# Layer 1's attention outputs: copied unscaled by ScalarE, multiplied by GpSimd

## What was changed

In layer 1 VectorE makes only the reciprocals, now in two buffers by turns. ScalarE copies the unscaled outputs from PSUM to `o_sb` after step 11, and GpSimd multiplies them by the reciprocals in place, at the end of its iteration of a group. `norm_done`, on which TensorE waits before it writes bank 7 again, is now signalled by ScalarE's copy. VectorE waits for the multiply of two groups back before it writes a reciprocal, and for those of a batch before it uses the batch in the gate. Layer 0 is unchanged.

```diff
--- before.py
+++ after.py
@@ -213,7 +213,7 @@
         mlo = sb("mlo", [G * TB, NG, P], BF16)
         dump = sb("dump", [P, 4, TB * P], BF16)
         oc = xT
-        rec = sb("rec", [P, TB, G])
+        rec = sb("rec", [P, 2, TB, G])
         oT = xns0[:, :, :].rearrange("p a c -> p (a c)"), xe[:, :, :, :].rearrange("p a n d -> p (a n d)")
 
         small = sb("small", [P, 8, 2 * NT])
@@ -252,10 +252,10 @@
                 v_saved lg_saved rec_ready sh_psum sh_h sh_y sh_saved
                 masked routed counts_ready gate_exp zeroed scattered
                 ld0 ld1 ld2 ld3 min0 min1 min2 min3 s_ready s_used mT_ready mh_ready ml_ready st_ready exp_done pv_done
-                o_copied oT_done norm_done v_ready
+                o_copied oT_done norm_done o_scaled v_ready
                 wu0 wu1 wd0 wd1 xe0 xe1 xeT_psum xeT_ready h_psum hb_ready h_ready mm2_done ye_ready yo0 yo1 gathered
                 oT2_psum oT2_ready s_psum z_part z_ready tanh_ready gate_ready sg_ready x_ready""".split()
-            unused = ("z_part sh_psum sh_h sh_y sh_saved gate_exp", "masked xn2_ready rope_q0 rope_q1 oT2_psum oT2_ready s_psum")
+            unused = ("o_scaled z_part sh_psum sh_h sh_y sh_saved gate_exp", "masked xn2_ready rope_q0 rope_q1 oT2_psum oT2_ready s_psum")
             S.append({n: sem(f"{n}_{L}") for n in names if n not in unused[L].split() and n not in LOADS})
 
             S[L].update(LOADS)
@@ -529,6 +529,13 @@
                         for i in range(k * 2 // slots, (k + 1) * 2 // slots):
                             open_gate((u - OPEN[0]) * 2 + i)
 
+                def scale_o(b, g):
+                    t = NG * b + g
+                    pool.wait_ge(s["norm_done"], t + 1)
+                    part = o_sb[:, bass.ds(b * TB, TB), g * G * DH:(g + 1) * G * DH].rearrange("p q (h d) -> p q h d", h=G)
+                    pool.tensor_tensor(part, part, rec[:, t % 2, :, :].unsqueeze(3).broadcast_to([P, TB, G, DH]), ALU.mult
+                                       ).then_inc(s["o_scaled"], 1)
+
                 def v_slot(b, g):
                     if not isinstance(b, int) or b:
                         wait_apart(pool, s["pv_done"], SUMMED[L] * (4 * b + g - 4) + SUMMED[L], passed_dve)
@@ -545,6 +552,11 @@
                             keep_causal(b, g)
                         else:
                             beside(NG * b + g, 0, 1)
+                            t = NG * b + g
+                            if t % (NG * HALF):
+                                scale_o((t - 1) // NG, (t - 1) % NG)
+                            if t % (NG * HALF) == NG * HALF - 1:
+                                scale_o(b, g)
 
                 def add_shared(k):
 
@@ -665,6 +677,13 @@
                     wait(act, s["oT_done"], 4 * b + g)
                     act.copy(oc[:, :], ps[:, 6, :]).then_inc(s["o_copied"], 1)
 
+                def o_take(b, g):
+                    t = 4 * b + g
+                    act.wait_ge(s["rec_ready"], t + 1)
+                    oT4 = ps[:, 7, :].rearrange("p (q h w) -> p q h w", q=TB, h=G)
+                    dst = o_sb[:, bass.ds(b * TB, TB), g * G * DH:(g + 1) * G * DH].rearrange("p q (h d) -> p q h d", h=G)
+                    act.copy(dst, oT4[:, :, :, 0:DH]).then_inc(s["norm_done"], 1)
+
                 def prev(b, g):
                     return (b, g - 1) if g else (b - 1, NG - 1)
 
@@ -699,6 +718,8 @@
                                     o_copy(*prev(b, g))
                                 if i == M_TURN[L] and not last:
                                     m_hi(b + (g + 1) // NG, (g + 1) % NG)
+                                if L == 1 and i == O_NORM[L] + 1 and not first:
+                                    o_take(*prev(b, g))
                                 if t - NG * HALF in TANH[L] and i in (3, n_steps - 2):
                                     tanh((t - NG * HALF - TANH[L][0]) * 2 + (i > 3))
                                 if L == 0 and b == NB - 1 and g >= 2 and i + 3 in GATE[L]:
@@ -706,6 +727,8 @@
                     for b in range(b0, b0 + HALF):
                         batch(b)
                     o_copy(b0 + HALF - 1, NG - 1)
+                    if L == 1:
+                        o_take(b0 + HALF - 1, NG - 1)
                 m_hi(0, 0)
                 attention(0)
 
@@ -1220,10 +1243,14 @@
                     t = 4 * b + g
                     dve.wait_ge(s["oT_done"], t + 1)
                     oT4 = ps[:, 7, :].rearrange("p (q h w) -> p q h w", q=TB, h=G)
-                    dve.reciprocal(rec[:, :, :], oT4[:, :, :, DH]).then_inc(s["rec_ready"], 1)
+                    if L == 1:
+                        wait(dve, s["o_scaled"], t - 1)
+                    dve.reciprocal(rec[:, t % 2, :, :], oT4[:, :, :, DH]).then_inc(s["rec_ready"], 1)
+                    if L == 1:
+                        return
                     dve.wait_ge(s["rec_ready"], t + 1)
                     dst = o_sb[:, bass.ds(b * TB, TB), g * G * DH:(g + 1) * G * DH].rearrange("p q (h d) -> p q h d", h=G)
-                    dve.tensor_tensor(dst, oT4[:, :, :, 0:DH], rec[:, :, :].unsqueeze(3).broadcast_to([P, TB, G, DH]),
+                    dve.tensor_tensor(dst, oT4[:, :, :, 0:DH], rec[:, t % 2, :, :].unsqueeze(3).broadcast_to([P, TB, G, DH]),
                                       ALU.mult).then_inc(s["norm_done"], 1)
 
                 def prev(b, g):
@@ -1247,6 +1274,7 @@
                                                  ).then_inc(s["sg_ready"], 1)
                     else:
                         dve.wait_ge(s["gate_ready"], 2 * b + 2)
+                        dve.wait_ge(s["o_scaled"], NG * (b + 1))
                         dve.tensor_tensor(yg_sb[:, at, :], yg_sb[:, at, :], o_sb[:, at, :], ALU.mult).then_inc(s["sg_ready"], 1)
                     dve.wait_ge(s["sg_ready"], b + 1)
                     dve.tensor_tensor(x_sb[:, at, :], x_sb[:, at, :], yg_sb[:, at, :], ALU.add).then_inc(s["x_ready"], 1)
```

## The computation

```python
# x: (8, 512, 128); 16 heads of 8; LN = layer norm; every layer: x = x + s * silu(f)
# layer 0: s = causal attention(xn) with rotary positions and an output projection
#          f = mixture of 8 experts, top 1
# layer 1:
xn = _layernorm(x)
q = (xn @ Wq + bq).reshape(B, N, H, Dh).transpose(0, 2, 1, 3)
k = (xn @ Wk + bk).reshape(B, N, H, Dh).transpose(0, 2, 1, 3)
v = k
attn = softmax(einsum('bhnd,bhmd->bhnm', q, k) * C ** -0.5)     # no mask
s = einsum('bhnm,bhmd->bhnd', attn, v).transpose(0, 2, 1, 3).reshape(B, N, C)
# f = top 2 of 8 experts, weighted, (512 hidden, gelu) + one shared expert
x = x + s * silu(f)
```

## Where the time went without the edit

| | |
|---|---|
| median of three runs | 1150.62 us (1145.72 to 1161.41) |
| the profiled execution | 1145.1 us, span 1143.4 us |
| busy over the span | PE 89%, VectorE (DVE) 77%, ScalarE (ACT) 57%, GpSimd (POOL) 38% |
| 1000 to 1060 us, layer 1's second half | PE 56.46, DVE 59.80, ACT 50.95, POOL 46.95 us busy of 60 |
| 1060 to 1100 us | PE 37.83, DVE 39.90, ACT 36.38, POOL 38.55 us busy of 40 |
| the chain that ended last, 1090 us to the end | VectorE's maxima 37.3% of it, weighted values on PE 19.2%, scores on PE 10.8%, exponentials 8.0% |

### Profiler output for the unedited kernel

How to read it: one execution, slowest core, us unless ns; L and a number is a source line. 1 busy time by engine, 2 the same in 40 slices (tenths; PEclk the granted TensorE clock), 3 DMA queues, 4 the chain that set the end, 5 groups by cost and what they waited for, 6 DMA issues and landing times. The chain is left out here.

```text
span 1143.4 us, 24474 instructions
## 1 busy us (share of the span) xinstructions
PE 1022.9 (89%) x7466; PEld 535.6 (47%) x7466; DVE 876.9 (77%) x2807; ACT 649.0 (57%) x1189; POOL 440.0 (38%) x522
## 2 busy tenths in 40 slices
PE   4686999987999999969997999999899999999996
PEld 2353434336986333446662222222698887222221
DVE  6698899983556999863358999999554455999994
ACT  1241477761225778736641688888322224888886
POOL 5773266550002776441133143342000001777960
PEclk9897999998999999989997799999999999999999
DMA  9466022227884322423362022122688886333102
GB/s 296 141 240 226 20 77 70 65 62 187 212 219 109 84 70 72 125 87 131 129 206 94 25 68 66 55 71 61 161 222 212 213 217 160 85 92 83 40 19 75
DMA packets 132964, 138.60 MB, mean 121 GB/s; under 512 B 17664, under 2 KB 98048, under 8 KB 132864
## 3 DMA queue, kind: packets, MB, share of 16 engines
q1 hardware_dynamic: 126720, 124.78, 38.0%
q0 software_dynamic: 6144, 12.60, 3.7%
HBM read 80.69 MB, written 49.81 MB: 114 GB/s over the span
## 5 line engine op out<-in xcount | busy, mean ns | idle before, releaser
L697 ACT ACTIVATE PT<-ps 128x512 f32<-128x512 f32 x832 | 445.6, 599 | 106.6 <-PE ps L920 99.7
L1210 DVE CUSTOM_DVE_ANT_0 dump<-ps,zero 128x512 bf16<-128x512 f32 x512 | 321.7, 682 | 3.8 <-PE ps L847 3.8
L847 PE MATMUL ps<-Ks,Qs 48*128 48x512 bf16 (+3 forms) x1024 | 305.2, 353 | 13.4 <-DVE xn_sb L1101 5.3
L920 PE MATMUL ps<-Qs,Ks 50*128 50x512 bf16 (+3 forms) x1024 | 267.4, 344 | 20.0 <-ACT PT L697 14.6
L880 PE MATMUL ps<-PT,Vs 128*32 128x512 f32 (+2 forms) x2560 | 239.0, 455 | 4.1 <-ACT PT L697 1.4
L1210 DVE CUSTOM_DVE_ANT_0 dump<-ps,cst 128x512 bf16<-128x512 f32 (+3 forms) x512 | 223.9, 483 | 16.7 <-PE ps L847 12.4
L920 PEld LDWEIGHTS ps<-Qs,Ks 50*128 50x128 bf16 x1024 | 65.7, 94 | 228.7 <-ACT PT L697 177.2
L537 POOL COPY Vs<-v_sb 128x128 f32<-128x128 f32 x64 | 18.7, 296 | 397.9 <-DMA ys_d<-ye 282.3
L723 ACT ACTIVATE PT<-PT 128x1024 f32<-128x1024 f32 x62 | 65.6, 1058 | 185.5 <-DVE PT L1302 185.5
L1302 DVE TENSOR_TENSOR PT<-ps,we 128x1024 f32<-128x1024 f32 x62 | 75.9, 1225 | 96.7 <-PE ps L984 96.7
L847 PEld LDWEIGHTS ps<-Ks,Qs 48*128 48x128 bf16 x1024 | 83.7, 93 | 91.3 <-DVE mx L1210 61.6
(11 more groups left out here) (156 smaller groups left out, 1035.4 us busy)
## 6 DMA issues: line engine op xcount, KB each, us to landing
we<-in_e_dram SPq DMA_DIRECT2D x62, 320.0 KB, 3.6
Qs<-qk_d SPq DMA_DIRECT2D x128, 96.0 KB
Ks<-qk_d SPq DMA_DIRECT2D x128, 96.0 KB
we<-in_e_dram SPq DMA_DIRECT2D x39, 258.0 KB, 2.8
xe<-xs_d SPq DMA_DIRECT2D x62, 128.0 KB, 3.2
ys_d<-ye SPq DMA_DIRECT2D x62, 128.0 KB, 3.5
xs_d<-zero SPq DMA_DIRECT2D x14, 512.0 KB, 6.3
qk_d<-part SPq DMA_DIRECT2D x16, 384.0 KB, 2.8
```

The lines of the kernel that those rows point to most:

```text
L697: act.activation(dst, src, ACT.Exp, scale=SCALE[L]).then_inc(s["exp_done"], 1)
L847: mm = pe.matmul(ps[:, bank, 0:keys], Qs[r, g, h % 2, qt * P:(qt + 1) * P], Ks[r, g, h % 2, 0:keys], start=True, stop=True)
L920: mm = pe.matmul(ps[:, bank, c0:c0 + 512 - q0], Ks[r, g, h % 2, kt * P:(kt + 1) * P], Qs[r, g, h % 2, q0:], start=True, stop=True, skip_gr ...
L1210: dve.tensor_tensor_reduce(dump[:, n % 4, 0:N], ps[:, 3 + (at - 1) % 3, 0:N], extra, 1.0, -3.0e38, ALU.add, ALU.max, mx[:, g, h, qt:qt + 1 ...
```

## Timing with the edit

Run time went down by 0.53%.

| | before | after |
|---|---|---|
| median of 13 runs each | 1146.94 us (1143.23 to 1171.11) | 1141.63 us (1137.63 to 1167.19) |
| ratio to before | | 0.9947, 95% interval 0.9929 to 0.9965 |

The change made the kernel faster by 0.53%, about 6 us. In some executions of every kernel TensorE's granted clock is lower and the time some 15 us longer; the medians here count them, the ratios don't. The profiled execution of the changed kernel ran at a mean granted clock of 0.944 and took 1154.8 us (before: 0.966 and 1143.4 us), so its span isn't compared, only stretches in which both had the full clock.

What follows compares the result with a forecast made beforehand. The prediction took VectorE to set the pace of layer 1's attention. Its sum was 7.5 - 1 - 0.5 - 1 = 5 us gained, from 1150.6 to 1145.5 us, with a range of 1137 to 1154 us.

Steps and rivals of the forecast that it cites:

- its gain of 7.5 us: Layer 1's attention: VectorE gives back 0.25 us a group in the 30 groups where maxima run beside it.
- its costs of 2.5 us: Layer 1's attention: 1 us not gained beside tanh, 0.5 us in the last two groups, about 1 us of stall.
- VectorE paces the groups, and 30 of 32 groups give back its time: Layer 1's attention: VectorE has no idle time around reciprocal and multiply; in 30 groups maxima run beside it.
- 0.25 us a group, 7.5 us in all: VectorE in layer 1's groups: 0.21 us of multiply plus 0.04 us of wait saved, in 30 groups.
- 1 us not gained in the four groups with tanh: ScalarE in layer 1: its copy of about 0.25 us finds no room beside tanh, 4 x 0.25 us.
- 0.5 us more in the last two groups: Layer 1's last two groups: without maxima, the chain goes through ScalarE and TensorE, costing 0.5 us more.
- GpSimd falls behind and stalls a tanh by 1 us: Layer 1's gather stage: multiplies of about 0.4 us put GpSimd some 4 us behind; with faster groups, about 1 us stall.
- The way to the other side: Layer 1's last six groups: GpSimd falls further behind, VectorE's reciprocal and tanh stall them 2 us each, giving 1158 us.
- The tail stays level: Kernel's very end: the copy and GpSimd's multiply hide behind the gate of batch 6, so no change.
- Nothing else moves: Outside layer 1's attention and the tail: not stated in the prediction, whose sum has no term for it.

## Afterwards

### Why the prediction was right, and which of its terms were not

The prediction was 1145.5 us, 5 us less than the median then known; measured were 5.3 us less between the medians of 13 runs (1146.94 to 1141.63 us) and 0.53% by the ratio. The direction and the size are right. The sum behind it is not: its gain of 7.5 us was 1.5 us too small, and its costs of 2.5 us were the wrong ones and some 1.7 us too small. That the two errors nearly cancel is luck. (The sum also gives 1145.6 and not 1145.5 us.)

The main cause: VectorE sets the pace of layer 1's attention, and the change shortens what it does in a group from a reciprocal, a wait and a multiply (0.49 us) to a reciprocal (0.17 us). Groups went from 10.62 to 10.31 us. With the multiply put back on VectorE beside all the rest of the change, the groups took 10.62 us again.

- **VectorE paces the groups, and 30 of 32 groups give back its time.** The pace is right, the count is not: 28 times. The first group of each half has maxima but no reciprocal beside them. The last two groups, without maxima, took 9.76 and 7.30 us, as before (9.77 and 7.30 us).
- **0.25 us a group, 7.5 us in all.** Too low: 0.31 us a group, 28 times, 8.7 us. The term that was mis-sized is the wait on the reciprocal's signal. It was read as the multiply's start less the reciprocal's end, 0.04 us. But an instruction that waits for nothing starts before the one ahead has ended: the maximum starts 0.17 us after the start of a reciprocal that lasts 0.24 us. Against that the multiply's 0.28 us held 0.11 us of wait. With the multiply left on VectorE and moved behind one maximum, that wait was gone and the groups took 10.43 us.
- **1 us not gained in the four groups with tanh, where ScalarE has no room.** Wrong: they went from 10.70 to 10.39 us, the full 0.31 us. ScalarE's copy of 0.26 us fitted in there too.
- **0.5 us more in the last two groups.** Wrong: nothing more. The copy fell into ScalarE's idle time, 1.0 us of it before the last copy.
- **GpSimd falls behind and stalls a tanh by 1 us.** It falls behind, but there was no stall: this cost was nothing. Its iterations were said to be as long as a group; they were 0.4 us shorter (10.18 against 10.62 us) and became 0.26 us longer (10.57 against 10.31 us). The margin of the seventh combine before its tanh fell from 7.5 to 0.9 us (0.3 us in a second profile). The estimate gave it 4.6 us to begin with, where the trace had 7.5 us. The way to the other side, VectorE's reciprocal held up by the multiply of two groups back, did not come about either: the groups kept to 10.31 us. With GpSimd's multiply made twice, that tanh waited 2.6 us and the median was 5.7 us higher, 1146.02 against 1140.33 us.
- **The tail stays level.** Wrong. The last gates do hide the copy and the multiply and end 0.30 us sooner after the last reciprocal (2.93 against 3.23 us), but from there to the end of the span it takes 3.7 instead of 2.7 us. GpSimd's drain at the end of its program was over 5.33 us after its last work in every trace; with the multiply as its last work that is 1.1 us after the last store has landed, and the span ends with it.
- **Nothing else moves.** That was assumed, and it cost some 3 us (2.0 + 1.2, below). The kernel before and the changed kernel with its tiles put back in their old place, profiled at a mean granted clock of 0.966 and 0.962, add up like this:

| stretch | before | changed, tiles in place | difference |
|---|---|---|---|
| start to the first reciprocal of layer 1 | 653.89 | 653.73 | -0.16 |
| first to last reciprocal, first half | 154.78 | 150.15 | -4.63 |
| seam, to the experts' third unit | 11.53 | 13.55 | +2.02 |
| third unit to the last | 141.20 | 141.33 | +0.13 |
| to the next reciprocal | 22.60 | 22.60 | 0.00 |
| first to last reciprocal, second half | 153.40 | 149.35 | -4.05 |
| last gates | 3.23 | 2.93 | -0.30 |
| the last store, to the end | 2.7 | 3.7 | +1.0 |
| span | 1143.4 | 1137.3 | -6.0 |

The attention and the gates give 8.98 us, and 2.0 us are lost at the seam from the attention to the experts, where TensorE's clock dips, and 1.0 us behind the last gate. The changed kernel itself also pays for the second buffer of reciprocals, which moves all later tiles by 64 bytes a partition: from the third unit to the last, layer 1's expert stage takes 142.35 instead of 141.20 us, 1.2 us more. The kernel before, with nothing but 64 unused bytes at that place, took 142.50 us for the same stretch.

That the dip is what the seam's 2.0 us are, its length bears out. From the last reciprocal to the experts' third unit it took 11.53 us in both profiles without a dip, 12.53 to 12.65 us in the three with two or three windows of 2 us below the full clock, and 13.30 to 13.55 us in the three with four or five. Open stays what sets it off. It was in all six profiles whose attention was changed in any way, that of the kernel with the multiply put back among them (there at 0.52 and 0.63 of the clock), and in neither of the two with the old attention. It stands behind idle stretches of TensorE that are there before and after, and whether a small shift in time decides was not tried. The Trainium skill, "VectorE: DVE Perf Modes", section "The DRAIN you can't avoid", says of eight copies in a row that a semaphore after each cost nothing extra. This trace disagrees for a reciprocal and the multiply that waits for it: 0.28 us from start to start with the wait, 0.17 us to an operation without one, and the measurement decides.

### What to carry to other kernels

Before work is moved off the pacing engine, look at the waits between its own instructions: putting one independent instruction between the reciprocal and the multiply that needs it brought 0.19 of the 0.31 us a group here (0.11 us of it the wait), and no other engine was loaded. Size a wait as the start-to-start time against a neighbour that does not wait, not as the gap between one row's end and the next row's start. A new buffer in the middle of the layout moves every later tile; put it last, or measure the move alone. Ask also which engine's program ends last: work that hides behind another engine's can still move the end.

### What was not expected of the hardware

- 64 bytes more in front of the later SBUF tiles made two DMA-fed expert stages slower, with no instruction changed: layer 1's from 141.20 to 142.50 us, and 20 units of layer 0 from 78.07 to 78.97 us. The Trainium skill, "DMA: Bandwidth & Descriptors", section "How a descriptor splits into AXI transactions", says that a descriptor which does not start on a 256-byte boundary costs extra beats. No run here shows whether that is the reason.
- GpSimd's drain at the end of its program ended 5.33 us after its last work in all eight traces. In the five in which GpSimd multiplies after the last group, the span ended 0.23 us behind the drain and 3.7 to 4.0 us after the last output sum; in the three in which it does not, 2.7 us after it.
- VectorE lost 0.11 us to a wait for its own instruction just ahead, and one instruction between the two hid it whole.
